# Turns of outputs, batch and maxima and the projection at the end of a group, behind its second half of the maxima

### Which function is being tuned?

```python
q, k, v = split(layernorm(x) @ w_qkv)         # 16 heads of 8 features; rotary on q and k
att = einsum('bhtd,bhsd->bhts', q, k) * scale
att = where(causal, att, -big)                # the first attention only
att = softmax(att)
y = einsum('bhts,bhsd->bhtd', att, v)
x = x + y.reshape(B, T, C) @ w_proj           # the second has biases and other weights
```

### Which lines change?

`quad_steps` appends the turns and the projection of a group at its end, behind the second half of the maxima, and one group earlier by number. The numbers of the groups are lowered by one to fit. Nothing else is touched.

```diff
         elif previous:
             steps.append(("weigh", len(groups) + g - LATE, 1))
 
-        if previous and g == 2:
-            steps.append(("turn_out", 1, 1))
-        if g == half + 2:
-            steps.append(("turn_out", 0, 0))
-        if project and g in (3, 4):
-            steps.append(("turn_batch", g - 3))
-        if project and g in (5, 6):
-            steps.append(("project", g - 5))
-        if g == turn_at:
-            steps.append(("turn_max", 1))
         done += costs[g] / sum(costs)
         now = []
         while following and following[0][2] < done - 1e-9:
...
         for x in range(PAIRS):
             steps.append(("scores", h, kb, x))
         steps += now[len(now) // 2:]
+
+        if previous and g == 1:
+            steps.append(("turn_out", 1, 1))
+        if g == half + 1:
+            steps.append(("turn_out", 0, 0))
+        if project and g in (2, 3):
+            steps.append(("turn_batch", g - 2))
+        if project and g in (4, 5):
+            steps.append(("project", g - 4))
+        if turn_at is not None and g == turn_at - 1:
+            steps.append(("turn_max", 1))
     assert not following and (turn_at is None or turn_at < len(groups))
     return steps
```

### What did one profiled run look like?

How to read it: one execution, slowest core, us unless ns; L and a number is a source line. 1 busy time by engine, 2 the same in 40 slices (tenths; PEclk the granted TensorE clock), 3 DMA queues, 4 the chain that set the end, 5 groups by cost and what they waited for, 6 DMA issues and landing times. The chain is left out here.

```text
span 1705.9 us, 41979 instructions
## 1 busy us (share of the span) xinstructions
PE 1561.9 (92%) x12160; PEld 683.6 (40%) x12160; DVE 1373.4 (81%) x3197; ACT 1139.8 (67%) x2360; POOL 308.7 (18%) x785
## 2 busy tenths in 40 slices
PE   5589998998999989984799999899989999998998
PEld 3334443443444357752123333233323333323766
DVE  6698887886888358884899999899989999942787
ACT  4417765765767767763058787688768877886776
POOL 5613333332332411133002000000000000000110
PEclk9859999998999999987579999999999999999999
DMA  5420111111111000017901111111110111000000
GB/s 151 142 67 31 40 51 33 52 39 34 55 35 32 3 1 1 0 28 120 171 14 30 31 31 31 33 30 31 31 32 24 33 33 23 12 2 1 13 19 19
DMA packets 100933, 66.36 MB, mean 39 GB/s; under 512 B 62728, under 2 KB 85512, under 8 KB 100704
## 3 DMA queue, kind: packets, MB, share of 16 engines
q1 hardware_dynamic: 100704, 63.60, 15.6%
HBM read 46.00 MB, written 17.56 MB: 37 GB/s over the span
## 5 line engine op out<-in xcount | busy, mean ns | idle before, releaser
L1125 DVE TENSOR_REDUCE ab_maxima<-ab_psA 128x1 f32<-128x512 f32 x1024 | 632.4, 682 | 19.3 <-PE ab_psA L1193 17.1
L1097 ACT ACTIVATE ab_weights<-ab_psB 128x512 f32<-128x512 f32 x1024 | 527.7, 604 | 143.8 <-PE ab_psB L1238 143.7
L1097 ACT ACTIVATE aa_weights<-aa_psB 128x512 f32<-128x512 f32 (+3 forms) x768 | 314.8, 501 | 149.7 <-PE aa_psB L1238 149.6
L1125 DVE TENSOR_REDUCE aa_maxima<-aa_psA 128x1 f32<-128x512 f32 (+3 forms) x640 | 366.1, 630 | 50.5 <-PE aa_psA L1193 49.4
L1193 PE MATMUL ab_psA<-K,Q 64*128 64x512 bf16 x1024 | 271.3, 405 | 23.2 <-DVE ab_maxima L1106 20.5
L1261 PE MATMUL ab_psO<-ab_weights,ab_values 128*9 128x512 f32 x2048 | 270.2, 600 | 9.1 <-issue 8.7
L1238 PE MATMUL ab_psB<-Q,K 64*128 64x512 bf16 x2048 | 275.6, 380 | 0.5
L1193 PEld LDWEIGHTS ab_psA<-K,Q 64*128 64x128 bf16 x1024 | 77.4, 94 | 311.3 <-DVE ab_maxima L1125 258.6
L1043 POOL TENSOR_SCALAR_AFFINE_SELECT aa_weights<-aa_weights 128x128 f32<-128x128 f32 x512 | 141.1, 292 | 303.0 <-ACT aa_weights L1097 293.7
L1193 PE MATMUL aa_psA<-K,Q 64*128 64x512 bf16 (+3 forms) x768 | 192.3, 347 | 0.8 <-DVE aa_maxima L1125 0.4
L1238 PE MATMUL aa_psB<-Q,K 64*128 64x512 bf16 (+3 forms) x1536 | 190.4, 329 | 1.5 <-ACT aa_weights L1097 0.2
(11 more groups left out here) (150 smaller groups left out, 1447.8 us busy)
## 6 DMA issues: line engine op xcount, KB each, us to landing
Q<-q_parts_b SPq DMA_DIRECT2D x288, 32.0 KB
K<-k_parts_b SPq DMA_DIRECT2D x288, 32.0 KB
Q<-q_parts_a SPq DMA_DIRECT2D x64, 96.0 KB
K<-k_parts_a SPq DMA_DIRECT2D x64, 96.0 KB
q_parts_a<-qk_split SPq DMA_DIRECT2D x24, 128.0 KB, 2.5
k_parts_a<-qk_split SPq DMA_DIRECT2D x24, 128.0 KB, 2.4
q_parts_b<-qk_split SPq DMA_DIRECT2D x24, 128.0 KB, 2.9
k_parts_b<-qk_split SPq DMA_DIRECT2D x24, 128.0 KB, 3.1
```

The costliest lines, as they stand in the source:

```text
L1097: act.activation(weights[:, weight_slot(unit), 0:n], psB[:, unit % SCORE_SLOTS, 0:n], ACT.Exp, scale=SCALE).then_inc(exp_done, 1)
L1125: dve.tensor_reduce(maxima[:, s].rearrange("p (j t) h -> p j t h", t=KB)[:, j:j + pairs, qt, half:half + 1], bank[:, 0:pairs * n].rearrang ...
```

### What were the times without the change?

| | before |
|---|---|
| median of three runs | 1706.08 us (1703.55 to 1707.14) |
| profiled execution, its own time | 1707.62 us |
| its span | 1705.9 us |
| PE busy | 1561.9 us (92%) |
| DVE busy | 1373.4 us (81%) |
| ACT busy | 1139.8 us (67%) |
| POOL busy | 308.7 us (18%) |
| mean granted clock of PE | 0.943 |
| maxima of the second attention on DVE, L1125, 1024 times | 632.4 us busy, 19.3 us idle before |
| weighs of the first attention on PE, L1261 | 161.0 us busy, 27.5 us idle before, 18.1 of it until POOL's masks |
| DVE busy from 1100 to 1200 us | 98.08 us of 100 |
| DVE busy from 300 to 400 us | 79.22 us of 100 |

### Faster or slower?

Run time stayed within half a per cent, up by 0.32%.

The changed kernel takes 1710.83 us (median of ten runs, 1708.03 to 1711.83), against 1705.68 us for ten runs of the kernel before that were taken beside them: ratio 1.0032, 95% interval 1.0021 to 1.0043. It is slower by about 5 us. The profiled execution took 1709.83 us, with a span of 1708.1 us.

What follows compares the result with a forecast made beforehand. DVE was taken to set the pace in the second attention, the first being mixed; 1706 - 4.5 - 2 - 3.6 gave about 1696 us, stated as 1698 because turns ask for a bank sooner, range 1688 to 1708.

Steps and rivals of the forecast that it cites:

- The step that failed: Second attention, 29 transposes of outputs: DVE's wait before the turn goes, part returns behind it; about 0.1 us recovered each.
- 2 us of gain: First attention: the turns ahead of the weigh recover 2 us there, by its smaller waits.
- two maxima and the turn as its stock: Second attention: DVE's backlog after the turn, while the weigh delays the next maximum, is worth two maxima and the turn.
- The bank that the turn waits for: A turn asks for a bank before the weigh gives DVE time to free one; forecast raised from about 1696 to 1698 us.
- the strongest way to the other side: Bank wait idles PE 0.2 us at most of 116 turns, weigh starves DVE: 12 us lost, 1714 us; slower given 0.14.
- The term for the projection: Second attention, six projections: results arrive about 1 us sooner, recovering 0.3 us each of DVE's 0.87 us waits.
- The term for the masks in the first attention: Transpose of maxima, 0.26 us, runs inside PE's wait for POOL's masks; 14 recorded waits, at least 3.6 us gained.

### Why was the prediction wrong?

**The main cause.** The kernel became slower by 0.32% (1705.68 to 1710.83 us, ratio 1.0032, 1.0021 to 1.0043) because the transposes of outputs now stand ahead of the weigh, the multiplication of weights and values that needs no bank of psA. With these transposes alone moved, the kernel took 1712.59 us, ratio 1.0045 (1.0028 to 1.0062), and its quads (timed from one reduction to the negative maxima to the next), leaving out the four in which the loop over the batches jumps back, grew by 10.6 us in sum; the transposes of maxima alone took 1.1 us off them, batch and projection alone changed them by 0.1 us.

**How it works.** psA has three banks. Right behind the second half of the maxima all are full, and DVE empties one in about 0.62 us. Before, PE used just this time for the weigh. After, PE asks for a bank there and stands 0.28 us (29 times in 620 us of the second attention, 7.9 us; before, none), then transposes, and then does the 1.05 us of the weigh, during which nothing new reaches DVE. When that weigh begins, at 1179.07 us, DVE has 0.40 us of a maximum left and the turn, whose reciprocal and product end at 1180.05; the next maximum reaches it at 1180.48. It runs dry for 0.43 us. Before, it had stood 0.25 us ahead of the same turn. The difference, about 0.18 us a turn, is the growth of the quad: 41.58 to 41.93 us with the two turns of outputs alone. The Trainium skill, Perfetto Trace Analysis, section Optimization Strategy, says that the same gap repeating on the engine that should be saturated can mean that there is too little room in SBUF or PSUM for the next tile. The trace agrees as far as the gap goes: 0.43 us returns at nearly each turn of outputs, with a bank asked for too soon; no run here had a fourth bank.

In the first attention, which has 6.6 of the 10.6 us, the same is seen where it was read: at the turn at 337 us both kernels are level up to the turn, DVE's 0.42 us ahead of it became 0.43 us behind it, and PE goes on with the scores 0.18 us later (338.33 against 338.15 us). But PE's wait for a bank is listed at 13 turns there, 3.3 us in all; where the rest of the 6.6 us comes from was not traced.

**The step that failed: that with the transposes of outputs ahead of the weigh DVE's wait before them goes and only a part of it comes back.** The forecast gained 0.1 us a turn of outputs; it was a loss of 0.18. With these transposes alone moved, the wait did go (7.1 us from 890 to 1490 us), but more than all of it came back: DVE stood 25.4 us ahead of the maxima where it had stood 14.9. In the first attention 2 us of gain were forecast, and the quads grew by 6.6 us. Two things were wrong in the step. The forecast gave DVE two maxima and the turn as its stock for the time of the weigh; it has 0.98 us of maxima, about one and a half, when the transposes begin, and PE starts the weigh only 0.58 us later, when 0.40 us are left. And the bank that the turn waits for was allowed 2 us in all, while PE stood 0.28 us at each turn of outputs, which is added to PE's chain and used up from DVE's stock at once. The bank is not the whole of it: with one maximum put between turn and weigh the transposes of outputs no longer waited for a bank, and the quad of the second attention was still 41.87 us, above the 41.58 of before. The text named the wait for a bank as the strongest way to the other side, 0.2 us at most turns, and gave it too little chance; that is what happened. Its price of 12 us would make 1718 us of 1706; the 1714 it named come out only if the gain at the masks, 3.6 us, is kept.

**The term for the projection was right in sign in the second attention, and small.** 0.3 us for each of six projections was forecast. With batch and projection alone moved, DVE's 0.86 us ahead of the projection became 0.16 + 0.50 us and a quad with two of them fell from 46.27 to 46.03 us, 0.72 us over three quads where 1.8 was forecast; in the first attention such a quad did not fall (32.14 and 32.21 us). What differs from the turn of outputs is seen in the rows: before, DVE stood 0.86 instead of 0.25 us, and its own work on the bank is 0.69 us, longer than a maximum. The transposes of a batch separate the two in part: DVE stood 0.25 us there too, its own work is 0.69 us, and from one group of four maxima to the next it took 3.33 us in both orders. So long work on DVE avoids the loss, and the gain is seen only where the wait before was long.

**The term for the masks in the first attention held, and was too large.** The transpose of maxima was to run inside the wait for GpSimd's masks, at 0.26 us. With this transpose alone moved, the plain quad of the first attention fell from 28.82 to 28.62 us, and the quads without a jump by 2.3 us in sum where 3.6 was forecast. But in the second attention, which has no masks, the same move made the quad 0.12 us longer, a cost that the sum didn't have.

**A later weigh was not the cause.** A late weigh would make PE wait for the exponentials or the masks that come late with it. With the transposes of outputs alone moved, it did not: 0.4 us for the exponentials in the second attention, as before, and in the first 16.8 us for the masks, as before, and 0.3 us instead of 0.5 for the exponentials. Batch and projection hold the weigh up as well, and there the second attention's quads got shorter. With one maximum put between turn and weigh, the weigh almost as late, 2.6 of the 4.6 us lost in the second attention came back.

**What the sum of the quads does not explain.** Over the quads without a loop jump the change costs 3.0 us in the first attention and 4.6 in the second; the four quads with a jump gave 3.9 us back in the profile (164.10 against 168.03 us), at a higher granted clock. The first attention's loss hardly reaches the time: changed alone it measured 1703.9 us, ratio 0.9992 (0.9974 to 1.0009), while the second alone measured 1.0018 (1.0002 to 1.0035). Nor do the times of the parts add up: the transposes of outputs alone cost 6.8 us, but the transposes of maxima alone and batch and projection alone gained 5.2 us each, far more than their quads did. One profiled execution differs from another also outside the timed quads, where almost none of the moved steps lie: 589.4 to 596.0 us over the eight kernels, the kernel before the longest. Why this and the clock after a jump differ was not found, so how much of the 5 us arises outside the quads without a jump stays open. In the first attention's quads with a projection the kinds do not add up either: the three parts sum to 0.62 us more, the whole change to 0.03; this stays open too.

### What carries over to other kernels?

When two engines run in step through a few shared banks, try to place work that needs no bank right where the banks are all full; here an operation that asked for a bank there made its engine stand and then pushed the bankless work into the time when the other engine needed to be fed. Before swapping two neighbours, count for both orders what the consumer has queued when the bankless work begins, not when the work ahead of it does: in the second attention turns whose consumer is done in 0.2 to 0.5 us lost, the two with 0.69 us did not. Read such changes from the period of a repeating stretch, which here repeats to hundredths of a microsecond, and treat each kind of move by itself, since they differed in sign.

### What did the runs show of the hardware?

The quads in which the loop jumps back contain a stand of PE of 3.2 to 4.8 us that the profile puts down to issue. Apart from the first quad of each attention, only there is the mean granted clock of a quad under 1.00. In the first attention their length follows the clock through the kernel before, the changed one and the six variants: 32.4 to 33.0 us at 1.00, 34.1 to 34.7 at 0.95, 34.97 and 35.43 at 0.90, 36.6 to 37.0 at 0.86. Of PE's two levels 1.00 is the 2.4 GHz; the values below it are means of a stretch that is partly at 1.2 GHz. Such a mean can move the time by several microseconds, as much as the whole change: two kernels with the same first attention had 0.95 and 0.86 in its two jumps, two others with the changed one 1.00 and 0.95 to 1.00. The Trainium skill, TensorE: Matmul & The Clock Gate, Part 1, says of the clock that "the default state is throttled, and activity releases the throttle"; the trace agrees as far as it goes, since behind the first quad the lower clock was seen only in quads that hold such a stand. The stand's length alone does not decide it: beside a stand of 3.2 us the mean was 1.00 in two kernels, 0.95 and 0.90 in two others.
